# Summing four heads' expert weights on GpSimd before one transpose, in a fused token, attention and expert kernel

**Trace summary.** One profiled execution on the slowest core, in us unless ns is written; L12 is line 12 of the kernel. 1 busy time (PEld: TensorE's weight loads), 2 busy tenths in 40 slices (PEclk: granted clock), 3 DMA queues, 4 the chain that ended last, 5 costly groups with the idle time before them and its releaser, 6 DMA issues.

```text
span 666.6 us, 14886 instructions
## 1 busy us (share of the span) xinstructions
PE 605.2 (91%) x4369; PEld 492.4 (74%) x4369; DVE 545.6 (82%) x1877; ACT 406.2 (61%) x1103; POOL 371.3 (56%) x454
## 2 busy tenths in 40 slices
PE   2967999999999999999879749999999999999897
PEld 1866988888888888888755527777776776776686
DVE  4573688888888888888755988999999999999991
ACT  2476688888888888888752515624634643653640
POOL 7374556555566656665511474674674674666550
PEclk9959899999999999999888869999999999999899
DMA  8850000000000000000000101000000002000000
GB/s 251 339 185 1 1 0 1 3 0 0 0 0 0 0 0 0 1 1 0 1 1 0 32 0 32 32 1 31 31 0 31 31 0 87 0 8 9 1 8 17
DMA packets 19271, 19.05 MB, mean 29 GB/s; under 512 B 2195, under 2 KB 17699, under 8 KB 18981
## 3 DMA queue, kind: packets, MB, share of 16 engines
q1 hardware_dynamic: 19236, 18.64, 8.2%
HBM read 12.87 MB, written 1.57 MB: 22 GB/s over the span
## 4 chain that ended last, share of the span: by engine, by line
DVE 39%; PE 22%; issue 16%; POOL 16%; ACT 2%; POOLq 1%; DVEq 1%; DMA 1%; SPq 0%; ACTq 0%
POOL rn L347 8%; DVE pxy L648 5%; DVE wh L664 5%; DVE ss L545 3%; PE psum L1046 3%; POOL pbias L362 3%; DVE S L560 3%; DVE nr L797 2%; DVE pTs L568 2%; DVE tix L750 2%; DVE dif L780 2%; PE psum L1240 2%; PE psum L1117 2%; DVE top L723 2%; PE psum L1236 2%
## 5 line engine op out<-in xcount | busy, mean ns | idle before, releaser
L412 POOL TENSOR_TENSOR pxy<-epx 128x1024 f32<-128x1024 f32 x48 | 90.4, 1905 | 74.0 <-ACT epx L976 74.0
L820 ACT ACTIVATE S<-S,rowmin 96x98 f32<-96x98 f32 (+1 forms) x256 | 103.4, 406 | 42.0 <-DVE rowmin L560 41.3
L560 DVE CUSTOM_DVE_ANT_0 S<-psum,pbias 96x98 f32<-96x98 f32 (+1 forms) x256 | 63.6, 302 | 39.4 <-POOL pbias L362 20.8
L347 POOL TENSOR_TENSOR rn<-rn,half 128x12 f32<-128x12 f32 x32 | 75.7, 2367 | 2.7
L362 POOL TENSOR_TENSOR pbias<-dist,slope 96x292 f32<-96x292 f32 x64 | 53.9, 843 | 33.4 <-POOL rn L347 13.3
L664 DVE SCALAR_TENSOR_TENSOR wh<-psum,gsil 128x1024 f32<-128x1024 f32 x48 | 58.3, 1217 | 8.9 <-PE psum L1223 8.2
L578 DVE TENSOR_SCALAR S<-S,rrec 96x98 f32<-96x98 f32 (+1 forms) x256 | 63.3, 307 | 2.3
L1046 PE MATMUL psum<-Wq_sb,xnT 128*128 128x128 f32 (+1 forms) x384 | 61.7, 285 | 0.0
L1046 PE MATMUL psum<-Wkv_sb,aT 128*128 128x128 f32 (+1 forms) x384 | 60.3, 281 | 0.0
L648 DVE SCALAR_TENSOR_TENSOR pxy<-psum,rz,pxy 128x1024 f32<-128x1024 f32 x48 | 58.2, 1274 | 0.0
L345 POOL TENSOR_SCALAR rn<-ss 128x12 f32<-128x12 f32 x32 | 11.0, 342 | 82.7 <-DVE ss L545 82.7
(11 more groups left out here) (146 smaller groups left out, 1468.3 us busy)
## 6 DMA issues: line engine op xcount, KB each, us to landing
oTs<-oT SPq DMA_DIRECT2D x8, 512.0 KB, 3.5
Wkv_sb<-Wkv SPq DMA_DIRECT2D x1, 2048.0 KB, 9.5
oT<-patches SPq DMA_DIRECT2D x4, 384.0 KB, 6.7
out<-hid SPq DMA_DIRECT2D x12, 128.0 KB, 1.7
Wq_sb<-Wq SPq DMA_DIRECT2D x1, 1024.0 KB, 5.0
Wout_sb<-Wout SPq DMA_DIRECT2D x1, 1024.0 KB, 11.6
Wup_sb<-WupT SPq DMA_DIRECT2D x1, 1024.0 KB, 13.5
down_sb<-downT SPq DMA_DIRECT2D x1, 1024.0 KB, 10.9
```

The lines of the kernel that those rows point to most:

```text
L347: nc.gpsimd.tensor_tensor(rn[:], rn[:], half[:, 0:4 * TPG], ALU.pow).then_inc(a_rn, 1)
L412: nc.gpsimd.tensor_tensor(pxy[:, h], e[:, h * EX:(h + 1) * EX].unsqueeze(2).broadcast_to([P, EX, NKEY]), e[:, RH * EX + h * NKEY:RH * EX + ...
L560: nc.vector.tensor_tensor_reduce(out=S[:, b, hh, lo:lo + cnt], in0=bank[3 + hh][0:QB, lo:lo + cnt], in1=pbias[:, hh, lo:lo + cnt], scale=1 ...
L820: nc.scalar.activation(S[:, b, hh, lo:lo + cnt], S[:, b, hh, lo:lo + cnt], ACT.Exp, bias=rowmin[:, b, hh, q:q + 1], scale=-1.0, accum_out= ...
```

**Timings so far.**

- median of 3 runs: 668.81 us (667.11 to 669.12)
- profiled execution: time, span: 668.43 us, 666.6 us
- TensorE busy (share of the span): 605.2 us (91%)
- VectorE busy: 545.6 us (82%)
- ScalarE busy: 406.2 us (61%)
- GpSimd busy: 371.3 us (56%)
- masked weights (line 664), 48 of them: 1217 ns each
- adds of two heads (line 421), 22 of them: 2367 ns each

**Computes.**

```python
def _L0_ffn_ref(hidden_states, W_up, W_down, W_q, keys, down_embed, up_embed):
    HEADS, NUM_EXPERTS, NUM_KEYS, K = 4, 1024, 64, 8
    ...
    sim = jnp.einsum('pbthn,hkpn->pbthk', q, keys)
    scores_xy, idx_xy = jax.lax.top_k(sim, K)
    ...
    all_scores = (sx[..., :, None] + sy[..., None, :]).reshape(b, t, h, K * K)
    all_idx = (ix[..., :, None] * nk + iy[..., None, :]).reshape(b, t, h, K * K)
    scores, pk = jax.lax.top_k(all_scores, K)
    indices = jnp.take_along_axis(all_idx, pk, axis=-1)
    de = down_embed[indices]
    ue = up_embed[indices]
    w = jax.nn.silu(jnp.einsum('btd,bthkd->bthk', hidden_states, de) * jax.nn.softmax(scores, axis=-1))
    experts_states = jnp.einsum('bthk,bthkd->btd', w, ue)
    dense = jnp.einsum('bti,di->btd', jax.nn.silu(jnp.einsum('btd,id->bti', hidden_states, W_up)), W_down)
    return dense + experts_states
```

**Modification.** GpSimd now adds three times a tile: head 0 into buffer 1, head 2 into buffer 3, then buffer 1 into buffer 3. TensorE transposes buffer 3 alone, eight blocks, and does so behind the next tile's expert products; ScalarE's copies of the result move behind its exponential. VectorE's writes of the four buffers wait for what last read each: the first add, the third add (buffers 1 and 2), the transposes (buffer 3). In the last two tiles only the first add is made, as before, and 24 transposes add the rest, now of buffers 1, 2 and 3.

```diff
--- before.py
+++ after.py
@@ -414,11 +414,15 @@
                     e[:, RH * EX + h * NKEY:RH * EX + (h + 1) * NKEY].unsqueeze(1).broadcast_to([P, EX, NKEY]),
                     ALU.mult).then_inc(f_px, 1)
 
-            def add_pair(t, k):
-                pool.wait_ge(f_wh, 4 * t + 2 * k + 2)
-                if k == 0:
+            def add_heads(t, into, other):
+                if into == 1:
+                    pool.wait_ge(f_wh, 4 * t + 2)
                     pool.wait_ge(f_last, t + 1)
-                nc.gpsimd.tensor_tensor(wh[:, 2 * k, :], wh[:, 2 * k, :], wh[:, 2 * k + 1, :], ALU.add).then_inc(f_sum, 1)
+                elif other == 2:
+                    pool.wait_ge(f_wh, 4 * t + 4)
+                else:
+                    pool.wait_ge(f_sum, 3 * t + 2)
+                nc.gpsimd.tensor_tensor(wh[:, into, :], wh[:, into, :], wh[:, other, :], ALU.add).then_inc(f_sum, 1)
 
             def counts(t):
                 pool.wait_ge(f_ohx, 3 * t + 1)
@@ -440,12 +444,13 @@
                 if b:
                     counts(t + 1)
                 if c:
-                    add_pair(t, 0)
+                    add_heads(t, 1, 0)
                 if b:
                     probabilities(t + 1, 2)
                     probabilities(t + 1, 3)
                 if c and not (isinstance(t, int) and t >= TILES - 2):
-                    add_pair(t, 1)
+                    add_heads(t, 3, 2)
+                    add_heads(t, 3, 1)
 
             steps(pool, step)
 
@@ -659,8 +664,11 @@
             def weights(t, h, at=0):
                 dve.wait_ge(f_sil, 4 * t + h + 1)
                 dve.wait_ge(f_dif, 4 * t + h + 1)
-                if h == 0 and (not isinstance(t, int) or t > 0):
-                    dve.wait_ge(f_trw, t)
+                if isinstance(t, int) and t == TILES - 1:
+                    if h < 2:
+                        dve.wait_ge(*((f_sum, 3 * t - 2), (f_trw, t))[h])
+                elif not isinstance(t, int) or t > 0:
+                    dve.wait_ge(*((f_sum, 3 * t - 2), (f_sum, 3 * t), (f_sum, 3 * t), (f_trw, t))[h])
                 nc.vector.scalar_tensor_tensor(
                     out=wh[:, h, :], in0=psum[:, at * 512:at * 512 + EXPERTS], scalar=0.0,
                     in1=gsil[:, h].rearrange("p x y -> p (x y)"), op0=ALU.is_ge, op1=ALU.mult).then_inc(f_wh, 1)
@@ -969,11 +977,11 @@
                     for h in range(RH):
                         silu(t, h)
                     last_silu(t, slot)
-                if d:
-                    w_copies(t - 1)
                 if b:
                     ac.wait_ge(f_arg, 4 * t + 8)
                     nc.scalar.activation(epx[:, other, :], epx[:, other, :], ACT.Exp).then_inc(f_exp, 1)
+                if d:
+                    w_copies(t - 1)
                 if a:
                     fT_copy(t + 2, slot)
                     sim_copy(t + 2, slot)
@@ -1223,7 +1231,7 @@
                     last = mm(bank[at + k][:], nrT[:, h, :], spread[:, k * 512:(k + 1) * 512], start=True, stop=True)
                 last.then_inc(f_dif, 1)
 
-            def weights_T(t, heads=(0, 2)):
+            def weights_T(t, heads=(3,)):
 
                 for e in range(EC):
                     for h in heads:
@@ -1244,8 +1252,8 @@
             def drain(t, slot):
                 pe.wait_ge(f_act, 2 * t + 2)
                 pe.wait_ge(f_wh, 4 * t)
-                pe.wait_ge(f_sum, 2 * t - 1)
-                weights_T(t - 1, (0, 2, 3))
+                pe.wait_ge(f_sum, 3 * t - 2)
+                weights_T(t - 1, (1, 2, 3))
                 pe.wait_ge(f_nrT, t + 1)
                 count_less_rank(t, 0)
                 down(1 - slot, range(FC // 2))
@@ -1260,10 +1268,10 @@
                 count_less_rank(t, 3, 2)
                 up(t - 1, range(EC // 2, EC))
                 down(slot, range(FC), 6)
-                pe.wait_ge(f_sum, 2 * t)
+                pe.wait_ge(f_sum, 3 * t - 1)
                 pe.wait_ge(f_last, t + 1)
                 pe.wait_ge(f_wh, 4 * t + 4)
-                weights_T(t, (0, 2, 3))
+                weights_T(t, (1, 2, 3))
                 pe.wait_ge(f_wT, 2 * t + 2)
                 up(t, range(EC), 6)
 
@@ -1280,14 +1288,14 @@
                     if d:
                         pe.wait_ge(f_wh, 4 * t)
                     count_less_rank(t, 0)
-                if d:
-                    pe.wait_ge(f_act, 2 * t + 2)
-                    pe.wait_ge(f_sum, 2 * t)
-                    weights_T(t - 1)
                 if b:
                     if c:
                         pe.wait_ge(f_gate, 4 * t + 4)
                     expert_dots(t + 1, other)
+                if d:
+                    pe.wait_ge(f_act, 2 * t + 2)
+                    pe.wait_ge(f_sum, 3 * t)
+                    weights_T(t - 1)
                 if c:
                     pe.wait_ge(f_wh, 4 * t + 1)
                     count_less_rank(t, 1)
```

**Predicted.** VectorE was taken to set the pace in the FFN stage (busy 23.42 of 25 us). Steady steps unchanged, 0.3 us gained in the last full step: 668.81 - 0.3 = 668.5 us, range 666.2 to 670.0.

**Effect.** The edit cost 0.52% of the run time.

The changed kernel takes 670.94 us (median of 14 runs, 669.17 to 673.47); the kernel before, measured beside it, 667.85 us (14 runs, 664.49 to 670.04). The ratio is 1.0052, 95% interval 1.0033 to 1.0071: slower by half a per cent, some 3.1 us. The profiled execution took 670.18 us, its span is 668.4 us.

The account below looks back on a forecast made before the run.

Parts of the forecast that it names:

- 0.3 us gained at the end: Last full step: products first, waiting for gates, then eight transposes; 0.95 - 0.5 = about 0.4 us earlier, booked as 0.3 us.
- neither becomes a new wait; ten steady steps stay as they are: Steady steps: third add ends about 503.1, before VectorE's second-head weights (507.71) and GpSimd's next work (506.64); no change.
- strongest way to slower: Third add beside VectorE's selection, sharing memory, delays it some 0.2 us in each of eleven steps: about 671.0 us; slower 0.12.
- The terms that held: Per step: halved transposes (1.91 us) save TensorE about 0.95 us without shortening it; GpSimd reaches some 17.9 us in 25.

**Why the prediction was wrong.**

The prediction was 668.5 us, no change, with 0.3 us gained at the end; the kernel became 3.1 us slower, and 670.94 us lies outside the range of 666.2 to 670.0.

Ten steps of the stage have three adds: a first one, eight steady ones and a last full one.

**Main cause.** In the steady steps GpSimd's third add is running when VectorE reaches the sum of the candidates (`cand`, two lists of best scores, 256 elements). The sum has both its inputs in SBUF and is held until the add ends: 1138 ns in the median instead of 424. VectorE sets the pace, so the hold goes almost whole into the step, which grows from 24.13 to 24.81 us; eight steps make 5.44 us. With the third add left out of the changed kernel, and so the sum of heads 0 and 1 missing from its result, the steady step was 24.08 us and the kernel took 666.76 us (the kernel before, measured beside it, 668.46); with an add of the same kind put into the kernel before, and nothing else, it took 671.73 us (668.46); with all three adds kept, the third moved behind VectorE's selection and the transposes behind TensorE's count for the second head's mask, the step was 24.07 us and the kernel took 666.07 us (667.39).

**The step that failed: "neither becomes a new wait; ten steady steps stay as they are".** The prediction asked only whether a semaphore would be waited for, and there it was right: the second head's weights and GpSimd's next product wait for nothing new. It did not ask what runs on VectorE while the new add runs. The trace of before had the answer. In the first tile's selection, ahead of the ten steps, where GpSimd was scaling by probabilities (`pxy`), two small operations of VectorE stand out (VectorE's and GpSimd's timelines):

```profile
364.55 3.78 POOL L412 TENSOR_TENSOR pxy<-epx 128x1024 f32<-128x1024 f32 x2 [6.34 <-ACT epx L976]
...
365.47 1.01 DVE L767 CAST tixf<-tix 128x32 f32<-128x32 uint32 x1
366.40 0.17 DVE L768 TENSOR_SCALAR tiy<-tix 128x32 f16<-128x32 uint32 x1
366.49 2.13 DVE L773 TENSOR_TENSOR chosen<-cand 128x256 f32<-128x256 f32 x1
```

The comparison `chosen`, 420 ns in the median of all twelve, took 2.13 us here and ended at 368.62, 0.29 us behind GpSimd's product (368.33).

**The rival was named, its price wrong.** The prediction's strongest way to slower was this collision, at an estimate of 0.2 us in each of eleven steps, 671.0 us. No row stood behind the 0.2 us, and the total agrees with the measured one by luck. A held operation costs the rest of the other engine's instruction: 0.68 us in each of eight steady steps, against which stand 1.12 us gained in the first step and, in the profiled execution, 0.55 us in the last: 3.78 us together, where the medians differ by 3.1.

The Trainium skill, page "SBUF — State Buffer", section "Who interferes with whom", says that a VectorE instruction with two SBUF inputs contends with a GpSimd instruction that reads SBUF, not with one that only writes it. Its section "SBUF: two separate sides" says that whichever of the two starts first keeps the shared ports for its whole instruction, and that the other is blocked. The traces agree, with VectorE as the later one: its operation ended 0.28 to 0.29 us behind the end of an add or a product however long it had been held, and took 0.42 us beside a GpSimd write.

**The terms that held.** TensorE's eight transposes took 1.04 us where sixteen had taken 1.91, and that hardly shortened a steady step: without the third add it was 24.08 us against 24.13. GpSimd's load came to 17.34 us in 25, against 17.9 forecast.

**The first step was left out of the sum.** Before, VectorE waited there 0.64 us for the sixteen transposes to release the first head's buffer, and 0.28 and 0.80 us for TensorE's counts that the second and last head's masks need. After, the first head's weights depend on an add instead, and the products come ahead of the transposes; of these waits 0.43 us for the last count is left, and the step took 24.42 us instead of 25.54, with the third add and without it.

**The 0.3 us at the end: the products' time was taken as given.** The prediction let TensorE's eight expert products of the last full step keep their time (4.21 us in the chain), begin 0.5 us later than the sixteen transposes had, and save 0.95 us of transposes. In the profiled execution they began 0.28 us later, 4.97 us into the step against 4.69, when VectorE's gates (`pxy`) were done; the eight transposes came to 0.87 us in the chain where sixteen had taken 2.84, and the products to 5.36: together 0.54 us earlier. TensorE waits ahead of this stretch (1.68 us before, 1.95 after), and its granted clock is low in it: 0.65 over the transposes before and 0.69 over the products after, between its two levels, 0.50 (1.2 GHz) and 1.00 (2.4 GHz); in a steady step with 1.00 the eight products take 3.60 us. The step was 23.99 us before and 23.44 in the changed kernel, but 24.81 in the changed kernel with a wait added that was already met and 24.64 without the third add. There the products took 6.73 and 6.56 us, at a granted clock of 0.54 and 0.56: 1.37 and 1.20 us more than 5.36, as the steps are longer. Why the clock stayed low longer in some executions is open.

**What to carry to other kernels.**

When work moves to GpSimd, lay its new instruction over VectorE's timeline and look at every VectorE operation with two SBUF inputs that begins in that time; idle time on GpSimd is no measure of what it costs VectorE. A held operation looks busy, not waiting: compare its row's minimum and maximum, or the busy time of an engine whose instructions did not change. If there is such an operation, move the add beside VectorE operations that read PSUM, as the masked weights did here, and check what then waits for the add: here the transposes had to move too, without which the kernel took 675.02 us instead of 666.07.

**What the runs showed of the hardware.**

- A sum of 256 elements on VectorE with both inputs in SBUF, 424 ns alone, ended 0.28 to 0.29 us after the GpSimd instruction beside which it began, whether that was the third add (501.23 to 502.36, the add's end 502.07) or an add of other data (528.26 against 527.97). That distance is the same for sums held to 609 ns and to 1209 ns, so 0.14 us at most of the 0.42 had passed before the add's end.
- The eight operations ahead of the sum (`top`, one SBUF input each) ran inside the third add and took 1.10 us together, as they did before without it. The sum itself took 424 to 426 ns beside a GpSimd write.
- VectorE's products with one input in PSUM and one in SBUF (`pxy`, 1024 elements) ran beside the same adds unharmed: 1272 to 1277 ns after, 1273 to 1276 before.
- A conversion of 32 elements with one input (`tixf`) was held too: 1.01 us beside GpSimd's product before (365.47 to 366.48, the product's end 366.45), 1.10 us in the changed kernel, against 0.18 us in the median of the steady steps. Every profiled execution has such a row in the first tile's selection, 1.01 to 1.20 us; no run tried it apart. The Trainium skill, page "SBUF — State Buffer", section "Who interferes with whom", counts a `cast` among the operations that can take the shared access, on conditions; these rows agree.
